# Two score groups at once over 32 rows, ahead of the transposes, and VectorE's small operations laced between the large ones

## The chip, the cores and the metric

One core of a Trainium2 chip runs the whole program. The metric is the device time of one execution, in microseconds (us). Lower is better.

## What is computed

Two transformer-like layers over 64 sequences of 64 tokens with 128 features (4096 tokens). The part that this change touches is the first layer's cross-attention with 16 heads of 8 features, and the routing of its result to 8 experts:

```
wq = (layernorm(x) @ wq_w.T + wq_b).reshape(b, t, 16, 8)
wk = (ctx @ wk_w.T + wk_b).reshape(b, t, 16, 8)
wv = (ctx @ wv_w.T + wv_b).reshape(b, t, 16, 8)
scores = einsum('bthd,bshd->bhts', wq, wk) / sqrt(8)
attn = einsum('bhts,bshd->bthd', softmax(scores), wv)
x = x + tanh(g) * (attn.reshape(b, t, 128) @ wo_w.T + wo_b)
logits = layernorm(x) @ Wg          # 8 experts, the best two of each token are taken
```

After it come a mixture of experts (each token's row is sent to its two experts' regions in memory, and blocks of 128 rows are worked through), a second attention and a second mixture. They are left as they are.

## The kernel before

The attention stage works through 16 units of 256 tokens (four sequences each). Every engine has its own instruction queue, in order, and the order in each is written out by hand in a function `it_a(u, s)` that is run for u from -3 to 15. One call of `it_a` holds pieces of several units, so that the engines overlap: on TensorE the transposed probabilities and the values of unit u, the scores of unit u+1, the queries and keys of unit u+2, the output projection of unit u-1, the logits of unit u-2 and the rank counts of unit u-3. In this document "iteration u" is that call. Semaphores named `S("...")` tie the queues together.

The names that matter, by engine:

- TensorE. `a_qk` (L1738) makes queries and keys of a unit in bank 4. `a_s(u, s, g)` (L1744) makes the scores of one of four groups of four heads in bank g % 2: four matmuls, one for each of four sequences (two positions p in the bank, two halves b of the output's partitions). The four heads of a group lie in 32 of the 128 rows. The queries of a group stand in `QT[:, s, g, :]` with the other 96 rows zero, and the contraction runs over all 128 rows; the keys `Kb` are four copies of 64 keys, each masked to one head. `a_pt` (L1755) transposes one group's probabilities in four transposes (banks 6 and 7), `a_v` (L1730) makes the values in bank 5, `a_pv` (L1760) multiplies probabilities and values, `a_at` (L1774) transposes the attention, `a_y` (L1779) projects it, `r_x`, `r_lg`, `r_rank` (L1790 to L1810) serve the router, `a_xt` (L1725) transposes the normalized input. `a_s` for group g waits until group g-1 has left VectorE.
- ScalarE. `a_qks` (L620) copies the queries out of bank 4 in four operations of 32 rows and the keys in four of 128 rows; `a_exp` (L630) takes exponentials, `a_pts` (L634) copies transposed probabilities out of the banks, `a_ats`, `a_xts` and `r_xts` are copies of 256 columns.
- VectorE. `a_vs` (L916) copies the values, in two operations of 64 rows. `a_max` (L927) and `a_sub` (L931), four times a unit, take each row's maximum over a bank and subtract it. `a_rec`, `a_nrm` (L936, L940) divide by the sums, `a_x` (L947) adds the projection to x; `sums`, `moments` are the layer norm's statistics; `norm` and `r_ln` normalize. The router's operations are `logits`, `largest`, `experts` (L956 to L976), `r_experts`, `r_hot`, `r_mask` (the mark of the chosen experts), and in the iteration after it `r_pos`, `r_own`, `r_sum`, `r_keep` (L1032 to L1052), the last of which writes the row numbers `rowu`. In iteration 11 (UT) a table of blocks is worked out (`t_full` to `t_first`), and `t_read` takes it in iteration 12.
- GpSimd. `rstd` (L464) makes the reciprocal deviations, `send` (L485) sends a unit's rows to the experts' regions in four indirect DMAs, `w12_low` (L516) prepares weights.
- SyncE. It loads `cT`, the context columns of unit u+2, when `a_v` of unit u is done (L416, L417). `a_qk` of unit u+2 waits for them.

## Time and profile before

| | us |
|---|---|
| median of 3 runs | 509.63 |
| lowest and highest | 507.76, 510.19 |
| profiled execution: its time | 511.61 |
| profiled execution: span of the trace | 509.7 |

The page of the profile gives the busy time of each engine and its share of the span, the costliest groups of instructions, and the DMA issues. A timeline lists instructions in order of time, with neighbours of one line merged: start, length from the first start to the last end, engine, line, operation, tiles written and read, count, and in brackets how long the engine stood idle before it and for whom. Ends of matmuls are modelled, so the distance between two starts is the surer measure on TensorE. A fp32 matmul is recorded as two instructions (two passes). [...]

### The profile page before, as it was taken

Reading aid. Unit: us, or ns where it says so; the run is one execution under the profiler, and the core shown is the slowest. Engines: PE = TensorE matmul, PEld = TensorE weight load, DVE = VectorE, ACT = ScalarE, POOL = GpSimd, SP = SyncE. Lnnn points to the kernel's source line nnn. Section 1 sums busy time; section 2 is a strip of 40 time slices with the busy share of each in tenths; the row PEclk is TensorE's granted clock in tenths of the full one; section 3 lists DMA queues with packets and bytes.
Section 4 is the critical chain, followed back from the end, with each engine's and each line's share of the span. In section 5 each row is a group of like instructions: output and inputs, shape, how many; then the busy total and the mean of one; then the engine's idle time right before and its main releaser. Section 6 shows DMA issues by size and latency. Waiting matters only on the chain.

```text
span 509.7 us, 13965 instructions
## 1 busy us (share of the span) xinstructions
PE 465.3 (91%) x4366; PEld 375.7 (74%) x4366; DVE 398.9 (78%) x1582; ACT 307.2 (60%) x750; POOL 221.7 (43%) x299
## 2 busy tenths in 40 slices
PE   2678999999999999999799999989998889889997
PEld 1356777777777677787578887768887877778996
DVE  5778899999989889687485667767799886777973
ACT  1566888877777777455356665565635447453553
POOL 4322145555554434467000177742777861214420
PEclk9999999999999999899999999998999999998999
DMA  8701011111111110134455664320100121000011
GB/s 242 306 12 53 14 32 33 42 36 37 36 36 33 33 55 22 38 105 115 115 170 167 172 177 121 104 64 18 27 21 22 53 62 43 12 0 2 1 43 41
DMA packets 45023, 34.60 MB, mean 68 GB/s; under 512 B 5922, under 2 KB 41122, under 8 KB 44708
## 3 DMA queue, kind: packets, MB, share of 16 engines
q1 hardware_dynamic: 30036, 20.55, 13.4%
q0 software_dynamic: 4128, 8.40, 6.0%
q10 hardware_dynamic: 10800, 4.92, 3.4%
q8 instruction: 30, 0.49, 0.4%
q14 instruction: 29, 0.24, 0.2%
HBM read 21.85 MB, written 11.99 MB: 66 GB/s over the span
## 4 chain that ended last, share of the span: by engine, by line
PE 57%; DVE 20%; issue 12%; POOL 3%; ACT 3%; SPq 2%; DMA 1%; DVEq 0%; POOLq 0%
PE bank L1717 13%; PE bank L1751 9%; PE bank L1924 5%; PE bank L2093 4%; PE bank L1906 4%; PE bank L1908 3%; PE bank L1907 3%; PE bank L2010 2%; DVE Pr L933 2%; DVE xs L1329 2%; DVE stat L839 2%; PE bank L1741 1%; DVE xn L857 1%; PE bank L1964 1%; PE bank L1785 1%
## 5 line engine op out<-in xcount | busy, mean ns | idle before, releaser
L1751 PE MATMUL bank<-QK 128*64 128x256 f32 x512 | 70.8, 399 | 9.4 <-ACT QK L626 5.8
L493 POOL DMA_INDIRECT sent<-xr,rowu x60 | 59.6, 993 | 45.2 <-DVE rowu L1052 28.4
L509 POOL DMA_INDIRECT yg<-done,gidx x64 | 64.0, 1000 | 32.1 <-issue 17.0
L468 POOL TENSOR_TENSOR ve<-mv,half 128x4 f32<-128x4 f32 (+1 forms) x40 | 8.9, 224 | 116.0 <-DVE mv L846 115.7
L638 ACT ACTIVATE PT<-bank 128x512 f32<-128x512 f32 x64 | 36.4, 602 | 33.7 <-PE bank L1717 33.0
L1751 PEld LDWEIGHTS bank<-QK 128*64 128x64 f32 x512 | 32.0, 140 | 27.8 <-ACT QK L626 7.1
L1310 DVE TENSOR_TENSOR act<-sil,bank 128x256 f32<-128x256 f32 x71 | 29.8, 420 | 28.6 <-ACT sil L688 28.0
L688 ACT ACTIVATE sil<-bank 128x256 f32<-128x256 f32 x71 | 27.2, 383 | 34.8 <-PE bank L1908 34.8
L929 DVE TENSOR_REDUCE mx<-bank 128x8 f32<-128x512 f32 x64 | 43.9, 686 | 5.3 <-PE bank L1751 4.5
L1924 PE MATMUL bank<-f0w_s,aT 128*128 x284 | 44.5, 279 | 0.9 <-DVE yb L1316 0.8
L933 DVE TENSOR_TENSOR Pr<-bank,mx 128x512 f32<-128x512 f32 x64 | 43.8, 685 | 1.7
L632 ACT ACTIVATE Pr<-Pr 128x512 f32<-128x512 f32 x64 | 36.9, 630 | 3.9 <-DVE Pr L933 3.9
L1924 PEld LDWEIGHTS bank<-f0w_s,aT 128*128 128x128 f32 x284 | 37.2, 191 | 2.2 <-issue 1.5
L791 ACT ACTIVATE hg<-bank 128x512 f32<-128x512 f32 x32 | 19.2, 599 | 31.9 <-PE bank L2082 28.5
L471 POOL TENSOR_TENSOR ln<-ve,half 128x4 f32<-128x4 f32 (+3 forms) x40 | 36.7, 918 | 0.0
L1717 PE MATMUL bank<-cst,Pr 128*128 128x128 f32 x256 | 36.7, 277 | 0.0
L1906 PE MATMUL bank<-f0w_h,xbh 128*128 x71 | 34.8, 490 | 0.4
L2093 PE MATMUL bank<-f1w_s,PT 128*128 128x128 f32 x256 | 33.9, 276 | 0.6 <-DVE xs L1541 0.5
L1769 PEld LDWEIGHTS bank<-Vb,PT 128*64 128x64 f32 x1024 | 32.5, 138 | 2.2
L683 ACT ACTIVATE xbh<-bank 128x128 fp32r<-128x128 f32 x71 | 19.7, 277 | 23.7 <-PE bank L1717 19.4
L857 DVE TENSOR_SCALAR xn<-xs,ln 128x128 f32<-128x128 f32 x96 | 30.5, 378 | 3.8 <-POOL ln L471 3.8
L1769 PE MATMUL bank<-Vb,PT 128*64 128x18 f32 x1024 | 32.0, 210 | 0.0
(263 smaller groups left out, 1246.3 us busy)
## 6 DMA issues: line engine op xcount, KB each, us to landing
xb<-sent SPq DMA_DIRECT2D x71, 64.0 KB, 2.6
done<-yb ACTq DMA_DIRECT2D x71, 64.0 KB
cT<-ctx_t_dram SPq DMA_DIRECT2D x16, 128.0 KB
f0w_s<-f_w_dram SPq DMA_DIRECT2D x1, 2048.0 KB, 11.4
Pr<-ctx_t_dram SPq DMA_DIRECT2D x8, 256.0 KB
QK<-ctx_tok_dram SPq DMA_DIRECT2D x8, 256.0 KB
out_dram<-xs SPq DMA_DIRECT2D x8, 256.0 KB, 2.3
xs<-x_dram SPq DMA_DIRECT2D x2, 512.0 KB, 6.0
```

Of the source, the lines that this page charges most:

```text
L471: nc.gpsimd.tensor_tensor(ln[:, bass.ds(u * n, n), 1], ve[:, h, 0:n], half[:, 2:3].to_broadcast([P, n]), ALU.pow).then_inc(S(f"ln{k}"), 1)
L493: nc.gpsimd.indirect_dma_start(sent, bass.IndirectOffsetOnAxis(ap=rowu[:, s, 2 * k + c:2 * k + c + 1], axis=0), rows[:, c, :], None).then_ ...
L509: nc.gpsimd.indirect_dma_start(yg[:, s, j, :], None, done[0:NBH * P, :] if u < UG else done, bass.IndirectOffsetOnAxis(ap=gidx[:, s, j:j + ...
L632: nc.scalar.activation(Pr[:, s, g, :], Pr[:, s, g, :], ACT.Exp).then_inc(S("a_exp"), 1)
L929: nc.vector.tensor_reduce(mx[:, g, :], scores(g), AX, ALU.max).then_inc(S("a_max"), 1)
L933: nc.vector.tensor_tensor(Pr[:, s, g, :].rearrange("p (m k) -> p m k", k=L), scores(g), mx[:, g, :].unsqueeze(2).to_broadcast([P, 8, L]), ...
L1717: last = nc.tensor.transpose(dst[:, P * c:P * (c + 1)], src(c), ident)
L1751: last = mm(bank[g % 2][L * b:L * (b + 1), 256 * p:256 * (p + 1)], QT[:, s, g, t:t + L], Kb[:, s, :, t:t + L], start=True, stop=True)
L1769: last = mm(bank[5][L * b:L * (b + 1), m:m + 18], PT[:, g, c:c + L], Vb[:, s, 2 * p + b, 2 * g + h, :], start=True, stop=True)
L1906: mm(bank[1 - k][:], xbh[:, 1 - k, :], high, start=True, stop=False)
L1924: last_mm = mm(bank[2][:, 0:D], aT[:, 1 - k, j, :], f0w3_s[:, bass.ds(e, 1), j, :].rearrange("p e n -> p (e n)"), start=j == 0, stop=j == 1)
L2093: last = mm(bank[(6, 0)[k % 2]][:, 0:D], hT[:, k % 2, P * c:P * (c + 1)], f1w2_s[:, c, :], start=c == 0, stop=c == 3)
```

## The change

1. Scores: the queries are no longer spread into zero-padded copies. `QT` is one tile of 128 rows; `a_s(u, s, first)` contracts over 32 rows and makes two groups in one call, eight matmuls on four tiles of the array (two row groups, two column halves) with the two groups in banks 0 and 1. It is called for groups 0 and 1 and then for groups 2 and 3, and waits for both banks.
2. ScalarE copies the queries in one operation of 128 rows and takes over `a_vs`.
3. TensorE's order in an iteration is new: scores 0 and 1 come right after the rank counts, `a_xt`, `a_at` and `a_v` follow; the four transpose groups of a unit are not broken up by scores; `a_y` comes before `a_qk`.
4. VectorE's order is new: `a_rec` and `a_nrm` of unit u-1 open iteration u instead of closing iteration u-1; the router's small operations stand between maxima and subtractions; `experts` comes ahead of the third maximum, and `r_mask` ahead of the fourth subtraction.
5. GpSimd runs `w12_low` ahead of `send`, and its fill of the zero rows of `QK` is gone.

The core of the diff:

```diff
-        QT = QK[:, 0:U4 // 2, :].rearrange("p u (a t) -> p (u a) t", t=2 * P).rearrange("p (s g) t -> p s g t", s=2)
+        QT = QK[:, 0, :].rearrange("p (s t) -> p s t", s=2)
...
-            nc.gpsimd.memset(QK[:, 0:U4 // 2, :], 0.0).then_inc(fill, 1)
...
                 for s in range(2):
-                    body_a(i * 2 + s, s, 2)
+                    rstd(1, i * 2 + (s + 1), 2)
                     w12_low(i * 2 + s)
+                    send(i * 2 + s, s)
...
-                for g in range(NG):
-                    rows_g = slice(32 * g, 32 * (g + 1))
-                    nc.scalar.activation(QT[rows_g, s, g, :], bank[4][rows_g, 0:2 * P], ACT.Identity, bias=bqs[rows_g], scale=float(DH) ** -0.5)
+                nc.scalar.activation(QT[:, s, :], bank[4][:, 0:2 * P], ACT.Identity, bias=bqs[:], scale=float(DH) ** -0.5)
...
+            def a_vs(u, s):
+                a.wait_ge(S("a_v"), u + 1)
+                for e in range(2):
+                    keys = slice(L * e, L * (e + 1))
+                    last = nc.scalar.activation(Vb[keys, s, :, :, DH * e:DH * (e + 1)],
+                                                bank[5][keys, 0:2 * P].rearrange("p (b h d) -> p b h d", b=4, d=DH), ACT.Copy)
+                last.then_inc(S("a_vs"), 1)
...
             def it_a(u, s):
+                if has(u - 1):
+                    a_rec(u - 1)
                 if has(u - 3):
                     r_pos(u - 3)
+                if has(u - 1):
+                    a_nrm(u - 1)
+                if has(u - 3):
                     r_own(u - 3)
-                    r_sum(u - 3)
-                    r_keep(u - 3, 1 - s)
...
-            def a_s(u, s, g):
-                if g == 0:
+            def a_s(u, s, first):
+                if first == 0:
                     pe.wait_ge(S("a_qks"), u + 1)
-                wait(pe, S("a_sub"), u * 4 + (g - 1))
+                wait(pe, S("a_sub"), u * 4 + first)
                 for p in range(2):
-                    for b in range(2):
-                        t = P * p + L * b
-                        last = mm(bank[g % 2][L * b:L * (b + 1), 256 * p:256 * (p + 1)], QT[:, s, g, t:t + L],
-                                  Kb[:, s, :, t:t + L], start=True, stop=True)
-                last.then_inc(S("a_s"), 1)
+                    for g in range(2):
+                        rows_g = slice(32 * (first + g), 32 * (first + g + 1))
+                        for b in range(2):
+                            t = P * p + L * b
+                            last = mm(bank[g][L * b:L * (b + 1), 256 * p:256 * (p + 1)], QT[rows_g, s, t:t + L],
+                                      Kb[rows_g, s, :, t:t + L], start=True, stop=True)
+                        if p == 1:
+                            last.then_inc(S("a_s"), 1)
```

VectorE's whole order in iteration u of the changed kernel: `a_rec(u-1)`, `r_pos(u-3)`, `a_nrm(u-1)`, `r_own(u-3)`, `r_ln(u-2)`, `norm(u+3)`, `a_max(u+1, 0)`, `r_sum(u-3)`, `a_sub(u+1, 0)`, `r_keep(u-3)`, `a_max` and `a_sub(u+1, 1)`, `a_x(u-1)`, `logits(u-2)`, `sums(u-1)`, `largest(u-2)`, `moments(u-1)`, `experts(u-2)`, `a_max(u+1, 2)`, `r_experts(u-2)`, `a_sub(u+1, 2)`, `r_hot(u-2)`, `a_max(u+1, 3)`, `r_mask(u-2)`, `a_sub(u+1, 3)`.

TensorE's: `a_pt(u, 0)`, `a_pt(u, 1)`, `r_rank(u-3)`, `a_s(u+1, 0)`, `a_xt(u+2)`, `a_at(u-1)`, `a_v(u)`, `r_x(u-2)`, `a_pt(u, 2)`, `a_pt(u, 3)`, `a_y(u-1)`, `a_qk(u+2)`, `r_lg(u-2)`, `a_s(u+1, 2)`, `a_pv(u, 0 to 3)`.

ScalarE's: `a_pts(u, 0)`, `a_pts(u, 1)`, `a_xts(u+2)`, `a_ats(u-1)`, `a_vs(u)`, `r_xts(u-2)`, `a_pts(u, 2)`, `a_pts(u, 3)`, `a_exp(u+1, 0)`, `a_exp(u+1, 1)`, `a_qks(u+2)`, `a_exp(u+1, 2)`, `a_exp(u+1, 3)`.

## Rows read from the trace of the kernel before

**Rows 1.** The page: busy us (share of the span), instructions; and one DMA issue.

```profile
PE 465.3 (91%) x4366; PEld 375.7 (74%) x4366; DVE 398.9 (78%) x1582; ACT 307.2 (60%) x750; POOL 221.7 (43%) x299
...
sent<-xr,rowu POOLq DMA_INDIRECT x60, 2.3
```

**Rows 2.** Windows: one stretch of 11.6 us, busy time by engine, clock, DMA.

```profile
130.00:141.60 11.60, 11.45 (x156) 8.75 (x154) 10.47 (x37) 9.32 (x21) 6.36 (x8) 1.00 0.11 34
```

**Rows 3.** Timeline of TensorE in iteration 9: start, length, line, tiles, count, idle before.

```profile
134.74 1.04 PE L1751 MATMUL bank<-QK 128*64 128x256 f32 x8
135.71 0.44 PE L1717 MATMUL bank<-cst,xn 128*128 128x128 f32 x2
136.08 1.08 PE L1751 MATMUL bank<-QK 128*64 128x256 f32 x8
...
139.45 0.59 PE L1742 MATMUL bank<-cT,wk_s 128*128 128x256 f32 x2
...
141.31 1.08 PE L1751 MATMUL bank<-QK 128*64 128x256 f32 x8
142.22 2.00 PE L1769 MATMUL bank<-Vb,PT 128*64 128x18 f32 x64
144.15 1.09 PE L1717 MATMUL bank<-cst,Pr 128*128 128x128 f32 x8
```

**Rows 4.** Timeline of TensorE later: eight instructions on four column tiles of 32.

```profile
323.72 0.43 PE L1973 MATMUL bank<-xT,w1r 128*32 128x128 f32 x8
```

**Rows 5.** Timeline of VectorE in iteration 9.

```profile
134.40 0.17 DVE L1052 CAST rowu<-kept_row 128x4 uint32<-128x4 f32 x1
...
135.52 0.85 DVE L920 COPY Vb<-bank 64x256 f32<-64x256 f32 x2
136.40 0.69 DVE L929 TENSOR_REDUCE mx<-bank 128x8 f32<-128x512 f32 x1
137.12 0.69 DVE L933 TENSOR_TENSOR Pr<-bank,mx 128x512 f32<-128x512 f32 x1
137.73 0.68 DVE L929 TENSOR_REDUCE mx<-bank 128x8 f32<-128x512 f32 x1
...
141.07 0.42 DVE L950 TENSOR_TENSOR xs<-bank,xs 128x256 f32<-128x256 f32 x1 [0.61 <-PE bank L1785]
...
142.44 0.69 DVE L929 TENSOR_REDUCE mx<-bank 128x8 f32<-128x512 f32 x1 [0.19 <-PE bank L1751]
```

**Rows 6.** Timeline of ScalarE in iteration 9.

```profile
140.51 0.60 ACT L638 ACTIVATE PT<-bank 128x512 f32<-128x512 f32 x1 [1.92 <-PE bank L1717]
...
142.05 1.88 ACT L624 ACTIVATE QK<-bank,bqs 32x256 f32<-32x256 f32 x4
```

**Rows 7.** Timeline of GpSimd: the first and the last of a unit's four sends; the power.

```profile
135.37 1.15 POOL L493 DMA_INDIRECT sent<-xr,rowu  x1 [2.07 <-DVE rowu L1052]
...
139.35 0.95 POOL L493 DMA_INDIRECT sent<-xr,rowu  x1 [0.30 <-issue]
...
144.22 0.73 POOL L471 TENSOR_TENSOR ln<-ve,half 128x2 f32 x1
```

**Rows 8.** Timeline of SyncE's queue: the load of context columns in iteration 9.

```profile
134.95 0.33 SPq L417 DMA_DIRECT2D cT<-ctx_t_dram  x1
```

**Rows 9.** Windows: clock, share of the DMA engines and GB/s behind that load.

```profile
136.60:136.85 0.25, 1.00 0.04 12
```

**Rows 10.** Line 938, a unit's reciprocal: durations min, median and max in ns, first to last start.

```profile
L938 DVE RECIPROCAL rec<-bank x16: 350/351/358, 38.2 to 209.3; 128x32 f32<-128x32 f32 x16
```

**Rows 11.** Timeline of VectorE: the reciprocals of units 1, 10 and 12.

```profile
51.11 0.36 DVE L938 RECIPROCAL rec<-bank 128x32 f32<-128x32 f32 x1 [0.41 <-PE bank L1769]
...
156.28 0.35 DVE L938 RECIPROCAL rec<-bank 128x32 f32<-128x32 f32 x1
...
181.05 0.35 DVE L938 RECIPROCAL rec<-bank 128x32 f32<-128x32 f32 x1
```

More of the change, by code:

```diff
@@ L418, in _ @@
                 if u == 1:
-                    sp.wait_ge(fill, 10)
+                    sp.wait_ge(fill, 9)
                     for e in range(E):
@@ L459, in _ @@
             nc.gpsimd.memset(chosen[:], 0.0).then_inc(fill, 1)
-            nc.gpsimd.memset(QK[:, 0:U4 // 2, :], 0.0).then_inc(fill, 1)
             pool.dma_start(f0g_s[:], f0_wg).then_inc(ld_f0g, 16)
-            pool.wait_ge(fill, 10)
+            pool.wait_ge(fill, 9)
             def rstd(k, u, n):
@@ L644, in _ @@
             a.wait_ge(prep, 3)
-            a.wait_ge(fill, 10)
+            a.wait_ge(fill, 9)
             def r_xts(v):
@@ L656, in it_a @@
                     a_pts(u, 1)
+                if has(u + 2):
+                    a_xts(u + 2)
                 if has(u - 1):
                     a_ats(u - 1)
-                if has(u + 2):
-                    a_xts(u + 2)
+                if has(u):
+                    a_vs(u, s)
                 if has(u - 2):
@@ L889, in _ @@
             v.wait_ge(ld_attn, 64)
-            v.wait_ge(fill, 10)
+            v.wait_ge(fill, 9)
             nc.vector.tensor_copy(bvb[:], colv[:, BV:BV + 1].to_broadcast([P, P]))
@@ L913, in split_biases @@
                 last.then_inc(S("rbias"), 1)
-            def a_vs(u, s):
-                v.wait_ge(S("a_v"), u + 1)
-                for e in range(2):
-                    keys = slice(L * e, L * (e + 1))
-                    last = nc.vector.tensor_copy(Vb[keys, s, :, :, DH * e:DH * (e + 1)],
-                                                 bank[5][keys, 0:2 * P].rearrange("p (b h d) -> p b h d", b=4, d=DH))
-                last.then_inc(S("a_vs"), 1)
             def scores(g):
@@ L1254, in it_a @@
                     a_sub(u + 1, 1 - s, 0)
-                if isinstance(u, int) and u == UT:
+                if has(u - 3):
+                    r_keep(u - 3, 1 - s)
+                if u == UT:
                     t_full_ends()
@@ L1258, in it_a @@
                     a_max(u + 1, 1)
-                if isinstance(u, int) and u == UT:
+                if u == UT:
                     t_owner()
@@ L1262, in it_a @@
                     a_sub(u + 1, 1 - s, 1)
-                if isinstance(u, int) and u == UT:
+                if u == UT:
                     t_expert()
-                if has(u + 1):
-                    a_max(u + 1, 2)
-                if isinstance(u, int) and u == UT:
                     t_before()
-                if has(u + 1):
-                    a_sub(u + 1, 1 - s, 2)
-                if isinstance(u, int) and u == UT:
-                    t_first()
                 if has(u - 1):
@@ L1280, in it_a @@
                     largest(1, u - 2, 2)
+                if u == UT:
+                    t_first()
+                if has(u - 1):
+                    moments(1, u - 1, 2)
+                if has(u - 2):
+                    experts(1, u - 2, 2)
+                if has(u + 1):
+                    a_max(u + 1, 2)
+                if has(u - 2):
+                    r_experts(u - 2)
+                if has(u + 1):
+                    a_sub(u + 1, 1 - s, 2)
+                if has(u - 2):
+                    r_hot(u - 2)
                 if has(u + 1):
@@ L1283, in it_a @@
                 if has(u - 2):
-                    experts(1, u - 2, 2)
-                if has(u - 1):
-                    moments(1, u - 1, 2)
+                    r_mask(u - 2)
                 if has(u + 1):
                     a_sub(u + 1, 1 - s, 3)
-                if has(u - 2):
-                    r_experts(u - 2)
-                    r_hot(u - 2)
-                    r_mask(u - 2)
-                if has(u):
-                    a_rec(u)
-                    a_nrm(u)
             for u in range(-3, UA):
                 it_a(u, u % 2)
+            a_rec(UA - 1)
+            a_nrm(UA - 1)
             def b_step(t, q, first, last):
@@ L1833, in it_a @@
                     r_rank(u - 3)
+                if has(u + 1):
+                    a_s(u + 1, 1 - s, 0)
+                if has(u + 2):
+                    a_xt(u + 2, s)
                 if has(u - 1):
@@ L1837, in it_a @@
                     a_v(u, s)
-                if has(u + 1):
-                    a_s(u + 1, 1 - s, 0)
-                if has(u + 2):
-                    a_xt(u + 2, s)
-                if has(u + 1):
-                    a_s(u + 1, 1 - s, 1)
                 if has(u - 2):
@@ L1847, in it_a @@
                     a_pt(u, s, 2)
-                if has(u + 1):
-                    a_s(u + 1, 1 - s, 2)
-                if has(u + 2):
-                    a_qk(u + 2, s)
-                if has(u):
                     a_pt(u, s, 3)
@@ L1855, in it_a @@
                     a_y(u - 1)
+                if has(u + 2):
+                    a_qk(u + 2, s)
                 if has(u - 2):
@@ L1858, in it_a @@
                 if has(u + 1):
-                    a_s(u + 1, 1 - s, 3)
+                    a_s(u + 1, 1 - s, 2)
                 if has(u):
```

21 lines of the change are left out of this document (10 added, 11 removed).

## The prediction, made before the changed kernel ran

> **What bounds the kernel now.** I read the page first: TensorE is busy 91% of the span, VectorE 78% [rows 1]. The change touches only the attention stage, so I asked when that stage runs. Its mark is the reciprocal of each unit: 16 of them from 38.2 to 209.3 us, 171.1 us for 15 iterations [rows 10]. From unit 1 (51.11) to unit 10 (156.28) it is 9 iterations of 11.69 us [rows 11]; in the steady middle it is 11.64 (TensorE's first scores at 134.74, the same again at 146.38). In such a stretch TensorE is busy 11.45 of 11.60 us, VectorE 10.47, ScalarE 9.32, GpSimd 6.36 [rows 2]. The idle gaps tell who waits: VectorE stands 0.61 us for the projection and 0.19 us for the fourth scores [rows 5], ScalarE 1.92 us for transposes [rows 6]. So TensorE sets the pace, with VectorE 1.1 us behind it. Less than 1.1 us off TensorE would be kept whole; beyond that VectorE, the hand-overs and the queues behind them decide. I therefore work out three loops.
>
> **The scores on TensorE.** One group is 8 instructions. It occupies 0.97 us before the next work starts (134.74 to 135.71), 0.91 the last time (141.31 to 142.22), and 1.01 for the two that follow a full-width transpose [rows 3]: 3.9 us a unit. On one tile, two passes of 256 columns take 0.59 us with a modelled length of 0.38 for the last, so one pass costs 0.21 to 0.22 [rows 3]. Eight in a row would start over 8 x 0.216 = 1.73 us. They take half, so the two column halves already run at once. Four at once is seen too: 8 instructions on four column tiles end within 0.43 us, when one of them is some 0.3 long [rows 4]; both passes of different tiles pair up. The changed pair of groups has 16 instructions on four tiles. If all four run at once it is 4 steps of 0.216 and about 0.1 for leaving the tiled shape: 0.97 us. Two pairs are 1.94 us instead of 3.9, so 1.96 off. What differs from the rows is that two of the tiles differ in rows, not columns; no row of this kernel shows that. I bound a pair from both sides: 0.97 (all four overlap, as four column tiles do), 1.73 + 0.1 (row groups exclude each other, as two passes on one tile do), and 3.5 if columns stop overlapping as well. I take 0.97, since [rows 4] is the nearest. There is one change of shape less per unit (8 to 7, some 0.1 us each), and the 0.15 us stop before `a_at` goes. TensorE's own work comes to 11.64 - 1.96 - 0.1 - 0.15 = 9.45 us.
>
> [...]
>
> **VectorE.** It gives `a_vs` away: 0.88 us from start to start [rows 5]. The rest is 11.64 - 0.88 - the two waits (0.69 and 0.19 from the end of the work ahead of them to their end) = 9.88 us. A subtraction starts 0.72 us after the maximum that it needs, but a maximum 0.61 us after a subtraction it does not need [rows 5]: waiting for one's own predecessor costs 0.11. Lacing takes that out of about eight places (three of four maxima, position, sum, row number, mark, reciprocal), 0.9 us: 9.0 us of work. So VectorE alone isn't the bound either.
>
> **ScalarE.** Four query copies of 0.46 [rows 6] become one, 1.4 us off; the value copies cost it about 0.8 (VectorE needs 0.42 for each [rows 5]; ScalarE's 256-column copies take 0.38 to 0.42). 9.3 - 0.6 = 8.7 us, under the others. Behind `a_vs` stand the copies for the logits and for transposes 2 and 3; by the walk below each is ready over 1 us before it is wanted.
>
> **The loop through both engines.** The first pair of unit u+2 waits for the last subtraction of unit u+1; that stands behind the logits of this iteration; these stand on TensorE behind the first pair of unit u+1. TensorE from that pair to the end of the logits: pair 0.97; 19 instructions of 128 columns at 0.11 (8 of them took 1.09 with a last of 0.27 [rows 3]) 2.05; values 16 x 0.03 = 0.46; three changes of shape 0.4; `a_qk` four passes 0.86; logits 0.33 and 0.26 to the end: 5.3 us. Then VectorE: logits 0.1, sums 0.4, largest 0.2, moments 0.14, experts 0.35, two maxima and two subtractions at 0.61 with three small ones at 0.1 between, the last one to its end 0.74: 4.1 us. Hand-overs 0.15. Sum 9.55. In this stretch there is a new wait: the load of `cT` starts when `a_v` ends, at 134.95 [rows 8], and its traffic is over by 136.60 to 136.85 [rows 9], 1.85 us later with its signal. Before, `a_v` ran 4 us ahead of `a_qk`; now only 1.6 us of other work lies between (`r_x`, two transpose groups, `a_y`). TensorE will stand 0.3 us at `a_qk` in every iteration; behind it are queued the logits and the second pair, and VectorE waits for both. The loop is 9.85 us.
>
> **The loop through GpSimd.** `r_keep` moves from VectorE's first us to behind the first subtraction. From the row numbers (134.40 [rows 5]) the first send starts 0.97 us later and the fourth at 139.35 [rows 7], 4.95 us after them; it lands 2.3 us later [rows 1]: 7.25 us. `r_ln` of the next iteration waits for it, and from `r_ln` to `r_keep` it is 2.5 us (four normalizations, the first maximum and subtraction). Sum 9.75. The power behind the sends (free after 5.9 us, 0.5 + 0.73 us [rows 7]) gives 9.6. Before, this loop had 2 us to spare; now it is as tight as the others. The moved `w12_low` falls into GpSimd's idle time.
>
> So an iteration is 9.8 us: three loops of 9.45, 9.75 and 9.85.
>
> **The sum.** Unit 1 took 12.95 (38.2 to 51.11) and unit 0 similar; there VectorE is the bound, through the layer norm's first statistics, and keeps the values' 0.88 and the waits for late scores (about 1 us each): 3.0 off together. Unit 2 to 10: 9 x (11.69 - 9.8) = 17.0. Units 11 and 12 took 24.77 [rows 11]; twelve small table operations, some 0.2 each, are no longer hidden in VectorE's waits, and `t_read` stops TensorE as before: 11.2 + 11.1, so 2.5 off. Units 13 to 15 took 28.25 (181.05 to 209.3): 9.8 + 8.5 for 14, which has no new queries, + 6.0 for 15 = 24.3, 3.9 off. Total 26.4. I take 25.1, as loops that are all tight rarely run at the longest alone (0.1 us for 13 iterations). Nothing is lost behind the stage: its first blocks need units 0 to 7 sent, which happens three iterations earlier, and all later sends are timed by the blocks. GpSimd's fill (gone) is hidden by loads. The profiled execution would come to 511.61 - 25.1 = 486.5, the median to 509.63 - 25.1 = 484.5.
>
> [...] TensorE alone would give 9.45 us and 480; with VectorE's part in the loop it is 484.5.
>
> **The rivals.**
> - Late loads. `cT`'s load shares the DMA engines with sends; if it lands 0.65 us later than in [rows 9], each iteration is 10.45 us: + 13 x 0.65 = 8, so 492.5. For it: traffic of the sends now falls nearer. Against: 34 GB/s is little [rows 2].
> - Passes in strict order. If the second pass of a matmul must start before the next tile's first, the pair is 5 steps, 1.08: + 0.22 in the loop, 487.5. Against: eight passes on four columns fit in 0.43 us [rows 4].
> - Row groups don't overlap (the change doesn't do what it says): pair 1.83, TensorE 9.45 + 1.72 = 11.2 us; 0.45 x 14 + 3 = 9 off: 500.5. For it: no row shows row groups at once.
> - Slower: 32-row matmuls lose the column overlap too. A pair is 16 x 0.216 + 0.1 = 3.5 us, an iteration 9.45 + 5.1 = 14.5: + 2.9 x 15 = 43, so 553. It decides from a pair of 2.05 us on, where TensorE's iteration is 11.6 again. Against: the same column halves overlap now.
>
> **How the numbers follow.** Forecast 0.66, late loads 0.11, strict order 0.08, no row overlap 0.08, slower 0.05, no difference for reasons I don't see 0.02. The range 478 to 497 holds the first three with TensorE's 480 as its lower end less 2; outside are 0.15. Over 0.5% (2.5 us, about what a measurement can tell from no change): faster 0.93, same 0.02, slower 0.05.
>
> **What would show it.** Right: 16 score instructions in about 1.1 us on the timeline; reciprocals 9.8 us apart; TensorE idle 0.3 us before `a_qk`; `a_x` without a wait but a short one before the logits; GpSimd's wait for row numbers near 2 us. Wrong: pairs of 1.8 us or more; iterations over 10.3 us with waits at L1741 or at `xr`; a stage after this one that starts later than the last unit allows.

## The result, and the profile after

The changed kernel takes 500.61 us (median of 6 runs, 499.15 to 503.66), the kernel before 508.93 beside it: ratio 0.984, 95% interval 0.982 to 0.986. The gain is 8 us, a third of the 25 that the prediction gave, and 500.61 lies outside its range of 478 to 497. The profiled execution took 503.66 us with a span of 501.8 and a mean granted clock of TensorE of 0.966; that of before took 511.61 with 509.7 and 0.99.

The page of the changed kernel, its first rows, the row of the scores and the load of `cT` (for before [rows 1]):

```profile
span 501.8 us, 13909 instructions
PE 449.1 (90%) x4366; PEld 371.7 (74%) x4366; DVE 386.0 (77%) x1550; ACT 298.9 (60%) x734; POOL 219.0 (44%) x298
PEclk9999599999998699799899999999999999999999
...
L1757 PE MATMUL bank<-QK 32*64 32x256 f32 x512 | 39.8, 430 | 10.5 <-DVE Pr L933 7.5
...
cT<-ctx_t_dram SPq DMA_DIRECT2D x16, 128.0 KB, 2.1
```

and the same strip of granted clock on the page of before:

```profile
PEclk9999999999999999899999999998999999998999
```

Each digit of a strip is one of 40 equal slices of the span, in tenths of full clock. The strip has what no step of the prediction had: dips inside the attention stage (slices 5, 13 and 14) and a deeper one than before just behind it (17). The windows of the changed kernel show them as numbers. Columns: stretch, length, busy time of PE, PEld, DVE, ACT and POOL, granted clock, DMA share, GB/s. They are a steady iteration, the stretch at half clock (0.50) around iteration 2, the one around iteration 12, and the stage from the first reciprocal to the last:

```profile
130.10:140.50 10.40, 9.67 (x152) 7.98 (x152) 10.04 (x37) 8.69 (x19) 6.19 (x8) 1.00 0.12 38
47.80:61.40 13.60, 13.60 (x135) 10.84 (x128) 7.75 (x18) 8.04 (x18) 1.04 (x3) 0.50 0.06 17
160.40:170.70 10.30, 9.96 (x67) 7.82 (x67) 7.18 (x25) 6.17 (x13) 4.26 (x7) 0.50 0.11 33
39.90:200.80 160.90, 149.29 (x2221) 122.39 (x2219) 140.61 (x521) 121.96 (x262) 77.89 (x107) 0.93 0.12 37
```

and the stage of the kernel before:

```profile
38.20:209.30 171.10, 165.64 (x2226) 127.09 (x2225) 152.03 (x550) 130.26 (x278) 79.09 (x108) 1.00 0.12 35
```

So the stage went from 171.1 to 160.9 us, with two stretches in it at half clock. The strip doesn't show everything: it counts the time ahead of the first change of clock as full (the window from 24.0 to 34.0 has 1.00). But the two pairs of scores there, at 24.33 and 29.23, take 1.98 us each, the pair at 36.13, behind the first change at 34.1, takes 1.09, and so do most from then on (1.98 again at 54.15, where the window above has 0.50). So I count the time ahead of 34.1 as half clock too. Before, the first change is at 22.5: eight instructions of scores take 1.97 us at 16.99 and 1.08 at 24.03. In the text, iteration u is measured from the reciprocal of unit u-1 to that of unit u.

TensorE's timeline in a steady iteration answers to [rows 3] (start, length, line, tiles, count, idle before):

```profile
130.27 1.09 PE L1757 MATMUL bank<-QK 32*64 32x256 f32 x16 [0.32 <-DVE Pr L933]
131.29 0.44 PE L1721 MATMUL bank<-cst,xn 128*128 128x128 f32 x2
131.57 0.38 PE L1721 MATMUL bank<-cst,att 128*128 128x128 f32 x2
131.88 0.69 PE L1738 MATMUL bank<-wv_eo,cT 128*64 128x64 f32 x16
133.01 0.44 PE L1721 MATMUL bank<-cst,xr 128*128 128x128 f32 x2 [0.44 <-DVE xr L865]
...
136.24 1.09 PE L1757 MATMUL bank<-QK 32*64 32x256 f32 x16
137.26 2.05 PE L1776 MATMUL bank<-Vb,PT 128*64 128x18 f32 x64
```

A pair of groups is eight fp32 matmuls and has 16 instructions in the record (a bf16 filler of run 3 has one: ten calls, x10). It takes 1.02 us (130.27 to 131.29, 136.24 to 137.26), where before one group took 0.97 and four took 3.9 [rows 3]. The 16 start in four sets of four, at 130.27, 130.54, 130.75 and 130.97. TensorE stops 0.44 us for `xr`, which it never did in the steady iterations before. Who makes `xr` late is on VectorE's timeline, with GpSimd's beside it:

```profile
131.38 1.58 DVE L865 TENSOR_SCALAR xr<-xs,ln 128x128 f32<-128x128 f32 x2 [0.27 <-DMA sent<-xr,rowu]
132.87 0.59 DVE L865 TENSOR_SCALAR xn<-xs,ln 128x128 f32<-128x128 f32 x2
```

```profile
131.59 1.27 POOL L517 TENSOR_TENSOR f0w_s<-f0w_s,f0w_h  x1 [0.33 <-ACT f0w_h L659]
135.65 1.04 POOL L492 DMA_INDIRECT sent<-xr,rowu  x1 [2.78 <-DVE rowu L1052]
```

The two normalizations into `xr` take 1.58 us instead of 0.60, and they run beside the subtraction of `w12_low`, which the change put ahead of the sends. The next two, `xn`, start when that is over and take 0.59. This happens in iterations 4, 5 and 7 to 10; in iterations 3 and 6 the subtraction misses `xr`.

### The profile page after: what moved, and what is told of

Read it like the earlier page. It is cut to its first block and busy times, and to the rows that moved or that the text cites. A ratio compares the mean times of both kernels' runs of the same rounds, so it can differ in the third digit from the quotient of the medians.

```text
span 501.8 us, 13909 instructions
## 1 busy us (share of the span) xinstructions
PE 449.1 (90%) x4366; PEld 371.7 (74%) x4366; DVE 386.0 (77%) x1550; ACT 298.9 (60%) x734; POOL 219.0 (44%) x298
## 5 line engine op out<-in xcount | busy, mean ns | idle before, releaser
L630 ACT ACTIVATE Pr<-Pr 128x512 f32<-128x512 f32 x64 | 39.9, 631 | 32.5 <-DVE Pr L933 32.4
L1757 PE MATMUL bank<-QK 32*64 32x256 f32 x512 | 39.8, 430 | 10.5 <-DVE Pr L933 7.5
L1721 PE MATMUL bank<-cst,Pr 128*128 128x128 f32 x256 | 39.2, 303 | 0.0
L470 POOL TENSOR_TENSOR ln<-ve,half 128x4 f32<-128x4 f32 (+3 forms) x40 | 36.7, 917 | 0.0
L636 ACT ACTIVATE PT<-bank 128x512 f32<-128x512 f32 x64 | 34.8, 590 | 3.0 <-PE bank L1721 2.8
L865 DVE TENSOR_SCALAR xn<-xs,ln 128x128 f32<-128x128 f32 x96 | 32.3, 393 | 3.8 <-POOL ln L470 3.8
L1776 PE MATMUL bank<-Vb,PT 128*64 128x18 f32 x1024 | 34.3, 215 | 0.0
L1721 PEld LDWEIGHTS bank<-cst,Pr 128*128 128x128 f32 x256 | 32.4, 156 | 1.4 <-issue 0.8
```

The source lines that it names most:

```text
L470: nc.gpsimd.tensor_tensor(ln[:, bass.ds(u * n, n), 1], ve[:, h, 0:n], half[:, 2:3].to_broadcast([P, n]), ALU.pow).then_inc(S(f"ln{k}"), 1)
L630: nc.scalar.activation(Pr[:, s, g, :], Pr[:, s, g, :], ACT.Exp).then_inc(S("a_exp"), 1)
L865: last = nc.vector.tensor_scalar(dst[:, c, :], xs[:, u * n + c, :], ln[:, u * n + c, 0:1], ln[:, u * n + c, 1:2], ALU.subtract, ALU.mult)
L1721: last = nc.tensor.transpose(dst[:, P * c:P * (c + 1)], src(c), ident)
L1757: last = mm(bank[g][L * b:L * (b + 1), 256 * p:256 * (p + 1)], QT[rows_g, s, t:t + L], Kb[rows_g, s, :, t:t + L], start=True, stop=True)
L1776: last = mm(bank[5][L * b:L * (b + 1), m:m + 18], PT[:, g, c:c + L], Vb[:, s, 2 * p + b, 2 * g + h, :], start=True, stop=True)
```

## The experiments

The theories bear the letters that the recorded expectations use. **C, the clock**: the shorter iterations are as predicted, near 10 us, but TensorE's granted clock is at half (0.50) for stretches of the stage, which it never was before (1.00 over the stage). **P, a collision**: `w12_low` beside `xr` makes iterations half a microsecond too long. **L, the loop with late loads**: TensorE's stop for `cT` at `a_qk` sets the iteration. **T, the tiling brings nothing** (it has no letter in the expectations): the prediction's third rival, which named 500.5 us; the gain comes from the order alone. D, F, G and W are rivals that single expectations name. Runs 1 to 4, 5 to 8 and 9 to 12 were each measured beside runs of the kernel before of their own, and each ratio is to those. Every run has one profiled execution, on which its timelines and iterations rest.

**1. Take the collision away.** The subtraction of `w12_low` is cut from 512 columns to 4. The kernel leaves out the low parts of these weights.

```diff
-tensor_tensor(f0w12_l[:, bass.ds(e, 1), :], f0w12_s[:, bass.ds(e, 1), :], ...
+tensor_tensor(f0w12_l[:, bass.ds(e, 1), 0:4], f0w12_s[:, bass.ds(e, 1), 0:4], ...
```

> The changed kernel with GpSimd's subtraction w12_low cut to 4 of its 512 columns (the low parts of the expert weights are left out; the order of everything stays). Theory P (the steady iteration of 10.47 us instead of 9.8 comes from w12_low running beside VectorE's normalization of xr, whose second operation takes 1.3 us instead of 0.34): both xr operations at 0.34, the iteration 0.6 to 0.7 us shorter (not the whole 0.98, as the wait for the sends then shows), 9.8 to 9.9; seven such iterations, 4 to 5 us off 500.6: about 496. Rival W (xr is long because it waits for the sends' DMAs or contends with their traffic): xr and the iteration stay, 500.6. Theory C (TensorE's clock is what took the most) says nothing else changes: the stretches at half clock stay at 30 us or more.

Measured: 496.83 us, ratio 0.975 (0.970 to 0.980). Its timeline, VectorE and TensorE:

```profile
128.50 0.60 DVE L865 TENSOR_SCALAR xr<-xs,ln 128x128 f32<-128x128 f32 x2
...
121.97 0.70 PE L1745 MATMUL bank<-xT,wq_s 128*128 128x256 f32 x2 [0.47 <-DMA cT<-ctx_t_dram]
123.48 0.17 DVE L962 COPY lg<-bank 128x16 f32<-128x16 f32 x1 [1.15 <-PE bank L1806]
```

`xr` is back at 0.60 and an iteration mostly at 10.1 to 10.2 (10.6 and 10.5 in 5 and 10), but two waits come out that the collision had hidden: TensorE stands 0.47 us for `cT`, and VectorE 1.15 us for the logits behind it. In the changed kernel TensorE stood for `cT` only in iterations without the collision (0.40 us at 103.6). Of the 0.98 us that the collision cost VectorE, only some 0.3 comes off an iteration; the rest goes into waits. The time of 496 was expected from iterations of 9.8 to 9.9 us, which did not come. The 30 us at half clock did not stay either: 13.6 of the stage in this profiled execution, where the changed kernel has 23.9. So that the time was met is in part luck.

**2. The same without leaving anything out.** `w12_low` waits until VectorE is past the normalizations.

```diff
+                pool.wait_ge(S("a_ln"), e + 7)
                 nc.gpsimd.tensor_tensor(f0w12_l[:, bass.ds(e, 1), :], ...
```

> The changed kernel with w12_low whole, but held until VectorE has signalled the normalization of unit u+3, so that it runs beside operations that read PSUM, in the 2.8 us in which GpSimd waits for row numbers. Theory P: same as with the subtraction cut away, xr at 0.34 and an iteration of 9.8 to 9.9 us, about 496. Rival W: 500.6. A third possibility: it slows the next VectorE operations (maximum, subtraction from PSUM) instead, then the iteration stays at 10.4.

Measured: 497.0 us, ratio 0.974 (0.968 to 0.980), the same as without the subtraction. Iterations 3 to 10 took 81.9 us by the reciprocals, in the changed kernel 83.9. The 2.0 us lie in the six iterations that had the collision; 3 and 6 differ by under 0.1. GpSimd's subtraction still takes 1.27 us; only its place has changed. Here too an iteration is 10.1 to 10.2 and not 9.8 to 9.9.

**3. Fill TensorE's early waits.** In the prologue and in iterations 0 and 1 TensorE gets 44 matmuls of 256 columns whose results nobody reads (here the largest group of them).

```diff
+FILLS = {(-1, 's0'): (5, 10), (-1, 's2'): (5, 10), (0, 's0'): (5, 4), (0, 'qk'): (4, 4), (1, 'qk'): (4, 6), (1, 's2'): (3, 10)}
+    mm(bank[b][:, 0:2 * P], onb[:], onb[:].unsqueeze(1).to_broadcast([P, 2, P]), start=True, stop=True)
```

> The changed kernel with 44 filler matmuls (bf16, 256 columns, results unused) on TensorE at the places where it stands idle in iterations -1 to 1: 10 before the first scores, 10 before the second pair, 4 and 4 in iteration 0, 6 and 10 in iteration 1. Theory C: the granted clock rises before 34.1 us (before the change it rose at 22.5), and doesn't fall at 47.8; iteration 2 takes some 10.2 us instead of 14.9, iteration 0 and 1 lose 1 to 2 us; 5 to 7 us off: 494 to 496. Rival D (VectorE's statistics and the POOL wait make those iterations long, the clock is only a sign): the clock rises earlier and the time stays within 1 us of 500.6, or grows by the fillers.

Measured: 494.07 us, ratio 0.970 (0.965 to 0.975). The first full clock comes at 14.8 us instead of 34.1 (ten fillers take 2.15 us at 12.94 and 1.26 at 18.44), there is a stretch at half clock from 25.0 to 35.2, and then none until 158.1. The 15 intervals between reciprocals sum to 153.2 us against 160.9: iteration 1 11.17 instead of 12.45, iteration 2 10.72 instead of 14.90, iteration 12 11.34 instead of 13.34, and the others equal within 0.15 each. So work that does nothing took 7.5 us off these three iterations, and those are the three that lay most at half clock. The reciprocals around iteration 2, first of the changed kernel, then of this run:

```profile
52.36 0.36 DVE L938 RECIPROCAL rec<-bank 128x32 f32<-128x32 f32 x1 [0.83 <-PE bank L1776]
67.26 0.35 DVE L938 RECIPROCAL rec<-bank 128x32 f32<-128x32 f32 x1
...
50.26 0.35 DVE L938 RECIPROCAL rec<-bank 128x32 f32<-128x32 f32 x1
60.98 0.35 DVE L938 RECIPROCAL rec<-bank 128x32 f32<-128x32 f32 x1
```

This is theory C, and rival D falls. Runs without fillers bear it out: iteration 2 took 10.70 us in run 2, at full clock, and 15.07 in run 1, mostly at half clock. Iteration 12 has no subtraction of `w12_low`. It took 11.34 us here, 11.35 in run 5, 11.34 in run 6 and 11.34 in run 11, all with 3.4 us at half clock, and 10.39 to 10.44 in runs 1, 2, 4 and 9, which have none there. So its whole way from 13.34 to 10.4 is the clock's, and the clock's share of the 15 intervals is 8.4 us.

**4. Both.** The late `w12_low` and the early fillers, with 12 fillers more in iterations 11 and 12.

> Both mends: w12_low held back, the fillers of iterations -1 to 1, and 12 more before the wait for the table in iteration 12 and before a_qk in iteration 11. Theories P and C together: the gains add, 4.5 + 6, and 2 more if the fall at 160 us goes: 488 to 490. If the clock falls more as VectorE's delay goes and TensorE's idle time moves, less.

Measured: 500.48 us, ratio 0.980 (0.974 to 0.986): a miss, the gains don't add. Iterations 1 and 2 are as short as in run 3, and 5 to 10 as in run 2. But 4 took 11.07 us, with a wait of 1.30 us for `cT`, and 13 and 14 took 12.48 and 13.21 us instead of 10.3 and 8.6, at half clock from 173.2 to 186.9. Just before that TensorE stood for a load, which landed 2.98 us after its issue instead of the usual 2.0 to 2.2:

```profile
171.65 0.67 PE L1746 MATMUL bank<-xT,wq_s 128*128 128x256 f32 x2 [1.36 <-DMA cT<-ctx_t_dram]
```

TensorE was busy 11.21 of the 13.2 us before the fall (160.0 to 173.2).

**5. Take the wait for `cT` away.** Four buffers instead of two, loaded two units ahead, with the late `w12_low`, no fillers.

```diff
-        cT = sb("cT", [P, 2, 4 * P])
+        cT = sb("cT", [P, 4, 2 * P])
...
-                sp.dma_start(cT[:, u % 2, 0:2 * P], ctx_t[:, 2 * P * (u + 2):2 * P * (u + 3)]).then_inc(ld_cT[u % 2], 16)
+                if u < UA - 4:
+                    sp.dma_start(cT[:, u % 4, :], ctx_t[:, 2 * P * (u + 4):2 * P * (u + 5)]).then_inc(ld_cT[u % 4], 16)
```

> The run with w12_low held back, and the context columns in four buffers instead of two, so that each load is issued two units earlier and lands an iteration before it is wanted. Theory L (the loop from the first pair through a_qk and the logits to VectorE sets the iteration, 10.15 us with a wait of 0.4 us at a_qk): TensorE no longer stops before a_qk, an iteration of 9.75 to 9.8 us, 13 x 0.4 = 5 us less in the stage. Rival G (the sends' loop through GpSimd, 9.75 by the prediction, is in truth at 10.1): the stop vanishes and another appears at xr, the iteration stays at 10.1. Theory C on the clock: as TensorE no longer stops for 0.4 to 1.4 us, fewer stretches at half clock; but the first rise stays late (after 30 us). 488 to 493.

Measured: 494.74 us, ratio 0.969 (0.966 to 0.973). Its windows: one whole iteration at full clock, the stretch just before the clock falls at 91.4, and six us of the stretch behind:

```profile
73.60:83.10 9.50, 9.43 (x154) 7.90 (x152) 9.23 (x36) 8.52 (x19) 6.15 (x9) 1.00 0.15 44
82.00:91.40 9.40, 9.29 (x154) 7.80 (x152) 8.73 (x34) 8.29 (x19) 6.25 (x8) 1.00 0.15 44
92.00:98.20 6.20, 6.20 (x51) 4.55 (x50) 5.69 (x18) 3.76 (x9) 3.36 (x6) 0.50 0.06 18
```

An iteration is 9.50 us, under the 9.75 to 9.8 that was expected, and TensorE is busy 9.43 of it: it meets TensorE's own 9.45, and the loop of 9.55 that the prediction had before it added the wait for `cT`. Theory L holds and rival G falls. But 30.7 us of the stage now lie at half clock, in five stretches: iterations 2, 6 and 10 took 14.01, 12.02 and 12.56 us, and the last 9.20 instead of 6.2 (there TensorE also stood 1.40 us for `xr`, which waited for the sends). The clock fell at 91.4 though TensorE had been busy 9.29 of the 9.40 us before. Theory C had expected fewer stretches and 488 to 493 us: both came out wrong.

**6. Four buffers and the early fillers.**

> The same with the 44 fillers of iterations -1 to 1. Theory C: the clock rises at 15 to 22 us and iteration 1 and 2 take 11 and 10.3 us; with the loop at 9.8 the time comes to 484 to 488, near the 484.5 that was predicted for a kernel in which neither the clock nor w12_low cost anything. Rival: the clock falls somewhere else instead (late in the stage, where iterations are thinner), and it stays above 490.

Measured: 493.37 us, ratio 0.967 (0.960 to 0.975), between 489.3 and 499.28. Without its longest execution the median is 491.02. The recorded rival (the clock falls somewhere else, and the time stays above 490) came true, not the 484 to 488. Of its iterations 2 to 10 eight took 9.50 to 9.98 us, and one, iteration 5, took 12.77; 6.9 us from just before its start lay at half clock:

```profile
68.00:77.70 9.70, 9.62 (x160) 8.07 (x158) 9.42 (x37) 8.73 (x20) 6.28 (x9) 1.00 0.15 43
77.70:84.60 6.90, 6.90 (x54) 5.25 (x55) 5.09 (x17) 4.14 (x10) 3.28 (x5) 0.51 0.07 21
```

Again TensorE had been busy before the fall, 9.62 of 9.70 us. The price can't be read from this iteration's neighbours (9.52 and 9.50), as iteration 5 is the longer one at full clock too: 10.52 against 10.17 in run 2, 10.70 against 9.99 and 9.94 in run 10. Iteration 10 gives it: 12.56 us in run 5, with the first stretch below around its start, and 9.75 here, at full clock (the second line):

```profile
132.40:139.20 6.80, 6.80 (x58) 5.11 (x55) 5.91 (x18) 3.98 (x9) 3.69 (x6) 0.50 0.06 19
129.67:139.41 9.74, 9.50 (x157) 7.94 (x154) 9.43 (x37) 8.65 (x20) 6.33 (x9) 1.00 0.13 40
```

2.81 us over 6.8 is 0.41 us for each microsecond at half clock. In the changed kernel it is 0.40 over iterations 1 and 2 (27.35 us against 21.89 in run 3, 13.6 at half clock), and 0.29 in iteration 12 (2.0 us for 6.9), where TensorE waits for the table.

**7. Is it the tiling or the order? Pairs of 32 rows in the old order.** The kernel before, with one query copy and `a_s` for two groups at the places where groups 0 and 2 were.

```diff
-                    a_s(u + 1, 1 - s, 1)
...
-                wait(pe, S("a_sub"), u * 4 + (g - 1))
+                wait(pe, S("a_sub"), u * 4 + first)
...
-                        last = mm(bank[g % 2][L * b:L * (b + 1), 256 * p:256 * (p + 1)], QT[:, s, g, t:t + L],
-                                  Kb[:, s, :, t:t + L], start=True, stop=True)
+                            last = mm(bank[g][L * b:L * (b + 1), 256 * p:256 * (p + 1)], QT[rows_g, s, t:t + L],
+                                      Kb[rows_g, s, :, t:t + L], start=True, stop=True)
```

> The kernel before with one part of the change alone: the scores over 32 rows, two groups at once, and the query copy in one operation; the order of every engine stays (the pairs stand where groups 0 and 2 stood). By the prediction's terms VectorE then sets the pace: 9.88 + 0.88 us of work and, as nothing stands between its second subtraction and the third maximum, a wait of 1.0 us for the second pair: 11.6 to 11.8 us, so about the 510 of before. If TensorE's share alone had decided, 9.6 us and 480. Theory C adds that TensorE, with 2 us less to do in each iteration, may drop to half clock: then it is slower than before, 512 to 520.

Measured: 567.75 us, ratio 1.107 (1.095 to 1.118). The prediction's terms gave no change and theory C at most 10 us more; it is 58. Timeline of TensorE and VectorE in one iteration:

```profile
131.79 1.09 PE L1751 MATMUL bank<-QK 32*64 32x256 f32 x16 [2.20 <-DVE Pr L931]
...
132.92 0.69 DVE L927 TENSOR_REDUCE mx<-bank 128x8 f32<-128x512 f32 x1 [1.18 <-PE bank L1751]
```

The pair needs both banks, so it waits for two subtractions, and VectorE then waits for the pair. The windows put TensorE at 187.03 busy of 224.2 us of stage; some 106 of the 224.2 lie at half clock, in 12 stretches (mean granted clock 0.76):

```profile
PEclk9976588578868877887999999999899999999999
```

How much of the 58 us is the waits and how much the clock isn't separated by this run, but the clock can't be all of it: iteration 10 took 14.25 us with 3.4 at half clock, which can cost at most 1.7 (a pair takes 1.98 us there instead of 1.09, less than twice). That leaves 12.5, where it was 11.64 before and the expectation had 11.6 to 11.8.

**8. The other half: the new order, scores over 128 padded rows.** The queries are padded copies again and the contraction runs over all 128 rows; all else is that of the change, `w12_low` and its collision too.

```diff
-                            last = mm(bank[g][L * b:L * (b + 1), 256 * p:256 * (p + 1)], QT[rows_g, s, t:t + L],
-                                      Kb[rows_g, s, :, t:t + L], start=True, stop=True)
+                            last = mm(bank[g][L * b:L * (b + 1), 256 * p:256 * (p + 1)], QT[:, s, first + g, t:t + L],
+                                      Kb[:, s, :, t:t + L], start=True, stop=True)
```

> The changed kernel with the scores again over 128 rows of zero-padded queries (two column tiles at once, 16 instructions in 1.8 us) and four query copies; the new order stays, two groups a call. By the terms: TensorE 9.45 + 1.7 = 11.1 us and no wait elsewhere, an iteration of 11.1 to 11.3 us; theory C: TensorE is as busy as before the change, so that the clock rises by 25 us and doesn't fall in the stage: about 503. So the row tiling is worth 0.7 us an iteration in the new order, and loses part of it to the clock. If the time is at or under 500.6, the tiling brings nothing here.

Measured: 507.43 us (10 runs), ratio 0.995 (0.993 to 0.997).

```profile
108.01 1.95 PE L1759 MATMUL bank<-QK 128*64 128x256 f32 x16
```

```profile
PEclk9999999999999999899899999999999999999999
```

The same 16 instructions over 128 rows take 1.95 us instead of 1.09, an iteration 11.4 to 11.8 where 11.1 to 11.3 and 503 us were expected, and no stretch of the stage is at half clock. The mean granted clock of all ten executions lies between 0.987 and 0.997, that of the changed kernel's ten (the result and run 11) between 0.959 and 0.983 (the time ahead of the first rise counts as full in both). So the falls come with the 32-row tiles and the single query copy that goes with them. The rest of the change alone brings 0.5%; with the tiles it is 1.6%. Theory T falls: the row groups do run at once. Its 500.5 us was the right number for a wrong reason, as this run, in which no row groups overlap, takes 507.4.

**9. More filling.** Run 2 and the early fillers, in each later iteration four fillers before `a_qk`, where TensorE waits for `cT`, and four before the table's wait in iteration 12.

> The changed kernel with w12_low held back, the 44 fillers of iterations -1 to 1, and from iteration 2 on 4 fillers (0.43 us at full clock) before a_qk, just where TensorE stood 0.4 us for the context columns (4 more before the table's wait in iteration 12). Theory C (the stretches at half clock are what the change lost; they come where TensorE has little to do): no stretch at half clock in the stage after the first rise, iterations of 10.15 us up to the last one, 489 to 491. Rival F (the fall is a matter of chance, fillers or not, or fillers only cost time): stretches as before, 20 us or more at half clock, 497 to 501.

Measured: 497.59 us, ratio 0.979 (0.974 to 0.985), a miss by 7 (the profiled execution is the fastest, 494.59). Iterations 4 to 10 took 10.1 to 10.5 us, so the four fillers hide in the wait. No stretch between the first and the last reciprocal is at half clock, as theory C expected. But `cT` came late twice: iteration 3 took 11.83 us, and 13, with a wait of 0.90, took 11.17. The last two took 9.02 and 7.22 instead of 8.55 and 6.2, also at full clock; with the same fillers run 10 has 9.02 and 6.52, and here TensorE also stood 0.39 us for `xr`.

```profile
67.47 0.70 PE L1746 MATMUL bank<-xT,wq_s 128*128 128x256 f32 x2 [1.63 <-DMA cT<-ctx_t_dram]
```

Late loads are no rarity: the two of run 4 and the two of this run took 3.0 to 3.8 us from issue to landing. In the three kernels with four buffers some loads took 3.0 to 3.5 us as well, but TensorE waited for none in the whole stage.

**10. Four buffers, late `w12_low`, and all fillers of run 9.**

> The same with four buffers for the context columns: the 4 fillers are now TensorE's own extra work, and not hidden. Without fillers this kernel had iterations of 9.5 us at full clock, but 20 to 31 us at half clock inside the stage. Theory C: an iteration of 9.9 us with no or few stretches at half clock, 485 to 488. Rival F: 9.9 us and the same stretches, 495 to 498.

Measured: 490.12 us (487.28 to 491.94), ratio 0.963 (0.961 to 0.965). It is the fastest of all and beats both kernels, though it is 2 us over what was expected. Its windows: an iteration, and the stretch from 32.8 to 227.4, which has no half clock:

```profile
59.85:69.79 9.94, 9.80 (x156) 8.29 (x156) 9.12 (x36) 8.53 (x19) 5.71 (x8) 1.00 0.13 39
32.80:227.40 194.60, 185.48 (x2621) 153.51 (x2620) 164.46 (x666) 145.33 (x336) 99.54 (x131) 1.00 0.17 50
```

The fillers cost 0.44 us an iteration (9.94 against 9.50), and the stage has no half clock at all behind its first reciprocal. That is no luck of the profiled execution: the mean granted clock of all four is 0.982 to 0.986, where run 6, the same but for the fillers of iterations 2 and later, has 0.945 to 0.968. How much of the 3 us between run 6 and this one is theirs isn't settled, as the intervals of the two ratios overlap and the two were not measured side by side.

**11. The changed kernel a second time.**

> The changed kernel as it is, beside the others, for the comparison: 500 to 502 and a ratio of 0.98; where its stretches at half clock fall (after 47 us, near 160 us) should repeat if they follow from the kernel's own course, and move if they are chance.

Measured: 502.36 us, ratio 0.986 (0.984 to 0.988). The time repeats; the stretches don't. Here the clock first rose at 48.1 us (34.1 in the result's execution), and the stretches lie at 116.4 to 123.2 and 164.2 to 167.6. Iteration 8 took 12.47 us in place of iteration 2; the other iterations from 3 to 10 agree within 0.3 us. So, going by two executions, the place of a stretch is no property of the code there, only that they come.

**12. Early fillers in the kernel before.** 22 matmuls ahead of scores in iterations -1 and 0, half as many as in run 3.

```diff
+                for _ in range({-1: 14, 0: 8}.get(u, 0) if isinstance(u, int) else 0):
+                    mm(bank[3][:, 0:2 * P], onb[:], onb[:].unsqueeze(1).to_broadcast([P, 2, P]), start=True, stop=True)
```

> The kernel before with fillers of its own: 14 before the first scores and 8 before those of iteration 0. Its clock rose at 22.5 us and stayed up. Theory C: at most 1 to 2 us to gain (507.5 to 509.5), since its TensorE was dense by itself; the fillers' gain of 6 us in the changed kernel then belongs to the change. Rival: the same 5 to 6 us come off, 504, and the fillers have nothing to do with the change.

Measured: 510.33 us (10 runs), ratio 1.001 (0.999 to 1.003). The fillers bring nothing where the clock is full anyway, so they are no gain of their own; in the changed kernel they brought 1.4% (ratio 0.970 against 0.984).

## Why the prediction was wrong, point by point

**The scores on TensorE: right.** Predicted 0.97 us for a pair, measured 1.02; TensorE's own iteration was predicted as 9.45 (its terms sum to 9.43) and is 9.43 busy in run 5. The step that nothing in the trace of before could show, row groups at once, held. 1.02 lies about midway between 0.97 and the 1.08 of "passes in strict order"; what decides is that the 16 start in four sets and not in five steps. The next work starts 0.32 us behind the last set, one step of 0.22 and 0.1 more. That is the size of the prediction's term for leaving the tiled shape, but what the 0.1 is no run shows. "Row groups don't overlap" (1.83) and the slower rival (3.5) are out by their size.

**A term was missing: the clock.** The text went through busy time, waits and loops, and took the clock of before, 1.00 in [rows 2], for granted. It is the largest part. In the changed kernel's profiled execution 23.9 us between the first and the last reciprocal lie at half clock; in the stage of before none do. By the comparison with run 3, iteration by iteration, that is 7.5 us, and 8.4 with what iteration 12 still lost there. Behind the last reciprocal it is not settled: the changed kernel took 301.0 us and run 3 298.6, with 10.2 and 3.4 at half clock, but run 2 took 298.7 with 10.2. Once every loop is tight there is little slack to take it up: 0.41 us for each us in runs 5 and 6.

Waits alone don't explain the falls. That of run 4 came behind a wait of 1.36 us for a load; those at 91.4 in run 5 and 77.7 in run 6 came behind stretches that are 99% busy (9.29 of 9.40 us, 9.62 of 9.70). I should have made a fall of the clock a rival, since the change takes work from TensorE and adds a wait for `cT`.

**`w12_low` "falls into GpSimd's idle time": wrong.** It does on GpSimd, whose wait for row numbers is 2.78 us. But it runs beside VectorE's `xr` in six of the eight times that it runs, and one of the two operations, the first in iterations 4 and 5 and the second in 7 to 10, takes 1.30 to 1.46 us instead of 0.34 (1.32 in the rows above). The prediction asked only whether the moved work's own engine had room, not what stood on the neighbour at its new place. Price: 2.0 us over iterations 3 to 10 (83.9 to 81.9 us), a third of a microsecond in each of the six. The medians differ by 3.6 (500.61 to 497.0); what is over 2.0 isn't shown to be the collision, as the clock differs between the two as well.

In the record the two end together: in the rows above VectorE's second operation began 0.04 us behind GpSimd's and ended 0.08 behind its end, and in all six cases the long one ended 0.08 behind, though in two it had begun first by the record, by 0.04 and 0.10 us. GpSimd's took 1.27 to 1.38 us in the six, and 1.27 in run 2, where it misses `xr`: only VectorE's grew. What makes it do so no run shows.

**The loop through both engines: right in size but for one term.** Predicted 9.55 without the wait for `cT`; run 5 gives 9.50, though there TensorE's own 9.43 may be what binds. The wait was set at 0.3 us and measured at 0.33 to 0.55 in iterations 3 to 10 of runs 1 and 2, and with it the iteration is 10.1 to 10.2 instead of 9.85. The load took 2.1 us (page) where [rows 9] gave 1.85. Four buffers take 0.7 us an iteration off, more than that wait by itself. The rival "late loads" named the place, and its 10.45 us is nearly the 10.49 that iterations 3 to 10 took, but 0.25 of that is the collision: that the two nearly match is luck. The loop through GpSimd, 9.75 predicted, was put too long: 9.50 was reached with the sends in it.

**The prologue: too optimistic.** With the 3.0 us split evenly between units 0 and 1, the first reciprocal was put at 36.7; it came at 39.9. Of these 3.2 us, 1.5 are an execution that ran later from the start: VectorE's first operation behind the statistics, which waits for ScalarE, starts at 8.23 us instead of 6.75 (6.5 to 7.4 in runs 1 to 12). In the rest the pair shows its other side. VectorE gets both banks at once or none:

```profile
26.34 0.69 DVE L929 TENSOR_REDUCE mx<-bank 128x8 f32<-128x512 f32 x1 [2.07 <-PE bank L1757]
...
37.26 0.69 DVE L929 TENSOR_REDUCE mx<-bank 128x8 f32<-128x512 f32 x1 [1.68 <-PE bank L1757]
```

and at half clock a pair takes 1.98 us. The "3.0 off together" counted on waits for late scores going away, and took the full clock for granted. At full clock the gain does come: iteration 1 took 12.95 us before, 12.45 in the changed kernel and 11.17 in run 3.

**The sum.** In spans, predicted 484.6, measured 501.8, 17.2 too long: 3.2 at the first reciprocal, 13.4 in the 15 intervals (160.9 against 147.5), 0.6 behind. Of the 13.4, 8.4 is the clock (run 3, and iteration 12), 4.7 is iterations 3 to 10, at 10.49 us instead of 9.9, and 0.3 is left over from the others. Of the 4.7, 2.0 is the collision (run 2), and the rest is gone with the wait for `cT` (run 5). With both put right and at full clock an iteration is 9.50 us, within 0.05 of TensorE's own 9.45 and of the loop's 9.55; the third loop, 9.75, was wrong.

**The range** was too narrow for a reason that its own cases show: all of them change the length of a steady iteration, and none changes the speed of TensorE. The sign, faster by over 0.5% with a chance of 0.93, came true.

**What stays open.** What takes the clock down while TensorE is 99% busy by the records. It happened with pairs of 32 rows and short iterations (runs 5 and 6), not in the stage with 128-row scores at 11.4 us (run 8) or before at 11.64, and not in run 10 behind its prologue, where each iteration had four full-width matmuls more. Which of the things that differ between these kernels decides is not shown, and the falls move from run to run. Why some loads of `cT` land a microsecond or more late (runs 4, 5, 6, 9 and 10), and why iteration 5 is longer than its neighbours in the new order (the result, runs 1 to 3 and 8 to 11), isn't known either. In runs 4 and 9 late loads are one reason why the gains didn't add.

## What to carry to other kernels

An edit that takes work from TensorE needs a term for its granted clock: read it by stretch in the kernel before, and price a microsecond at half clock by a comparison of iterations (measured here: 0.41 us where TensorE is the bound, and 0.29 in an iteration where it waits). Here it took back 8.4 us of the stage. When an operation moves, look at what the other engines run beside it at the new place, not only at its own engine's idle time: here a moved operation of 1.27 us made its neighbour's 1.32 instead of 0.34. And a call that fills two banks waits here for both to be free, 2.20 us in the old order (run 7) and 0.32 in the new one, so its gain hangs on what the order puts in front of it: the same tiles were 1.6% faster in one order and 10.7% slower in the other, part of it by the clock.

## What the runs showed of the hardware

Four matmul tiles of 32 rows by 64 columns run at once: 16 fp32 instructions of 256 columns start in four sets of four and take 1.02 us to the next start; with 128 rows they take 1.95 to their end against 1.09 (run 8). Three things were not expected. The granted clock fell to 0.50 and 0.51 of full behind stretches in which the records have TensorE busy 9.29 of 9.40 and 9.62 of 9.70 us (runs 5 and 6). Matmuls whose results nobody reads shortened a kernel by 1.4% (run 3 against the result), and didn't change another one. And beside one GpSimd subtraction of 1.27 us a VectorE operation of 0.34 us took 1.32; with the subtraction cut short (run 1) or moved (run 2) it took 0.34 again.
